# Dense node attention with the sources on the partitions, and edge counts kept by source

## What was changed

The logits are laid the other way: 125 sources on the partitions, and destinations along the row in seven strips, six of 500 and one of 125. A batch is five source tiles of one strip (5x500 numbers per partition); 35 batches make one attention. The exponent stands straight in the layout that the product with `H` needs as its weights, so the transposes and their copies go; the sum of a row comes from a column of ones in `H`. With x = s + d - m the exponent is written as exp(-relu(-(relu(0.8 s + 0.8 d) + (0.2 d - m)) - 0.2 s)): two passes of ScalarE with a bias per source, one add (VectorE, or GpSimd for batches 1 and 3 of each strip), a third pass of ScalarE for the exponent, and one product with the counts on VectorE. The maximum per destination is still taken by destination tile, from a penalty that `count_edges` now stores; d and 0.2 d - m are spread over the partitions by small products per strip. `count_edges` stores the penalty by destination and the counts by source, the second cast by GpSimd. The loops of `attend_nodes` are written out.

```diff
 def count_edges
+            def one(m, i, kept):
+                pool.wait_ge(block_kept, kept + 2)
...
+                pool.wait_ge(sources_stored[m], i * 16 + 16)
...
+                pool.tensor_copy(by_source[0:P, m], turned[:, m]).then_inc(sources_made, 1)
...
             def keeps(j, odd, i, m, blocks=TB):
                 act.wait_ge(sums_stored[m], i * 16 + 16)
+                act.wait_ge(sources_made, j + 1)
...
-                    act.activation(total[:, a * P:e * P], flip[0:GD, f % 4, 0:(e - a) * P], ACT.Copy).then_inc(flip_kept, 1)
+                    act.activation(total[:, a * P:e * P], flip[0:GD, f % 4, 0:(e - a) * P], ACT.Relu, bias=big[:, 0:1], scale=-BIG).then_inc(flip_kept, 1)
...
-                sp.dma_start(counts[bass.ds(j * GD, GD), :], total[:]).then_inc(stored, 16)
+                sp.dma_start(absent[bass.ds(j * GD, GD), :], total[:]).then_inc(stored, 16)
+                sp.wait_ge(sources_made, j + 3)
+                sp.nop(nofuse=True)
+                sp.dma_start(sources[bass.ds(j * ROWS, ROWS), :], by_source[:, m].rearrange("p h d -> p (h d)")).then_inc(sources_stored[m], 16)
 def attend_nodes
+STRIP = 4
+STRIPS = tuple((a, min(STRIP, T - a)) for a in range(0, T, STRIP))
+BATCHES = len(STRIPS) * NG
+SLOTS_E = 4
+PENS = 2
+BY_POOL = (1, 3)
...
+        def _(pool):
+            for v in range(BATCHES):
+                if pooled(v):
...
+                    pool.tensor_tensor(slot(v), slot(v), across[:, n % 2, 1, 0:wide_of].unsqueeze(1).to_broadcast([P, GT, wide_of]),
+                                       ALU.add).then_inc(added_by_pool, 1)
...
+            for v in range(BATCHES):
+                n, b = strip_of(v)
+                if v + 1 < BATCHES and not pooled(v + 1):
+                    adds(v + 1)
+                weigh(v)
+                if n and b == 0:
+                    outs(n - 1)
+                for t in MAXIMA[v]:
+                    maximum(t)
...
+            def lifts(v):
...
+                for k in range(GT):
+                    t = b * GT + k
+                    last = act.activation(slot(v)[:, k], across[:, n % 2, 0, 0:STRIPS[n][1] * P], ACT.Relu, bias=s_high[:, t:t + 1], scale=0.8)
+                last.then_inc(lifted, 1)
+
+            def exponents(v):
...
+                for k in range(GT):
+                    t = b * GT + k
+                    act.activation(slot(v)[:, k], slot(v)[:, k], ACT.Relu, bias=s_low[:, t:t + 1], scale=-1.0).then_inc(bounded, 1)
+                act.wait_ge(bounded, (v + 1) * GT)
+                act.activation(slot(v), slot(v), ACT.Exp, scale=-1.0).then_inc(raised, 1)
...
+            for v in range(BATCHES):
+                n, b = strip_of(v)
+                coming = b == NG - 2 and n + 1 < len(STRIPS)
+                if coming:
+                    turned_rows(n + 1)
+                exponents(v)
+                if coming:
+                    rows_across(n + 1)
+                if v + 2 < BATCHES:
+                    lifts(v + 2)
...
+            for v in range(BATCHES):
+                n, b = strip_of(v)
+                first, tiles = STRIPS[n]
+                coming = b == 2 and n + 1 < len(STRIPS)
+                if coming:
+                    turn(n + 1)
+                pe.wait_ge(weighed, v + 1)
+                for a in range(tiles):
...
+                    for k in range(GT):
+                        last = pe.matmul(acc[:, a, 0:C + 1], slot(v)[:, k, a * P:(a + 1) * P], H[:, b * GT + k, 0:C + 1],
+                                         start=(b == 0 and k == 0), stop=(b == NG - 1 and k == GT - 1))
...
+                if coming:
+                    spreads(n + 1)
```

More of the change, by code:

```diff
@@ L722, with count_edges @@
 ROWS = 128
-def count_edges(nc, g, counts, weights, rows_of):
+def count_edges(nc, g, absent, sources, weights, rows_of):
     with Phase(nc) as ph:
@@ L768, in count_edges @@
         sums_stored = [ph.sem(f"sums_stored{m}") for m in range(2)]
+        sources_stored = [ph.sem(f"sources_stored{m}") for m in range(2)]
+        sources_made = ph.sem("sources_made")
+        passed = ph.sem("passed")
         block = ph.block()
@@ L787, in _ @@
                                         bass.IndirectOffsetOnAxis(ap=g.window_row[:, m:m + 1], axis=0)).then_inc(landed, 16)
+            pool.wait_ge(cleared, 3)
+            def one(m, i, kept):
+                pool.wait_ge(block_kept, kept + 2)
+                pool.sem_inc(passed, 1)
+                pool.wait_ge(sources_stored[m], i * 16 + 16)
+                pool.sem_inc(passed, 1)
+                pool.tensor_copy(by_source[0:P, m], turned[:, m]).then_inc(sources_made, 1)
+            with pool.Fori(0, GROUPS // 2 - 1) as i:
+                for m in range(2):
+                    one(m, i, (i * 2 + m + 1) * TB)
+            one(0, GROUPS // 2 - 1, (GROUPS - 1) * TB)
+            one(1, GROUPS // 2 - 1, BLOCKS)
         @block.vector
@@ L915, in keeps @@
                     act.wait_ge(block_used, b + 3)
-                    for out, h in ((turned, 0), (sums[0:P, m], 1)):
+                    for out, h in ((turned[:, m], 0), (sums[0:P, m], 1)):
                         last = act.activation(out[:, :, s * BLK:s * BLK + BLK].rearrange("p h (q d) -> p q h d", d=SUB),
@@ L2223, in begin, with maxima_plan, attend_nodes @@
         return begin
-def attend_nodes(nc, g, counts, XT, loads, turn, last, out):
-    W = 6
+STRIP = 4
[4 more added lines that the diff above has]
+BY_POOL = (1, 3)
+def maxima_plan():
+    plan, at = [[] for _ in range(BATCHES)], STRIPS[0][1]
+    for n, (first, count) in enumerate(STRIPS[1:]):
+        begin, end = max(n * NG - 3, 0), n * NG + 2
+        for a in range(count):
+            plan[begin + a * (end - begin) // count].append(at)
+            at += 1
+    return plan
+def attend_nodes(nc, g, absent, sources, XT, loads, turn, last, out):
+    MAXIMA = maxima_plan()
     with Phase(nc) as ph:
-        e_room = ph.sb("e_room", [128, 2, N])
-        e = e_room[0:P]
+        own = ph.sb("own", [128, 2, GT, STRIP * P])
+        spare = XT[0:P].rearrange("p h n -> p (h n)")
+        flat = [own[0:P, k].rearrange("p k n -> p (k n)") for k in range(2)]
+        flat += [spare[:, k * GT * STRIP * P:(k + 1) * GT * STRIP * P] for k in range(2)]
         taken = [0]
@@ L2248, in attend_nodes @@
             ph.sems.append(loaded)
+        room_of = own[:, 1].rearrange("p k n -> p (k n)")
+        x_tile = room(GT * KH * P).rearrange("p (k h n) -> p k h n", k=GT, h=KH)
+        wide = room(KH * P).rearrange("p (h n) -> p h n", h=KH)
         prod = room(C)
         col = room(KH)
-        wide = room(KH * P).rearrange("p (h n) -> p h n", h=KH)
-        x_tile = room(GT * KH * P).rearrange("p (k h n) -> p k h n", k=GT, h=KH)
-        H = ph.sb("H", [P, T, C + 1])
+        H = ph.sb("H", [P, T, C + 2])
         S = ph.sb("S", [P, N])
[L2255 to L2266, removed]
+        seen = ph.sb("seen", [P, N], BF16)
+        pen = ph.sb("pen", [128, PENS, N], BF16)
+        count = ph.sb("count", [128, SLOTS_E, GT, GT * GD], U16)
+        s_high = ph.sb("s_high", [P, T])
+        s_low = ph.sb("s_low", [P, T])
+        d_of = ph.sb("d_of", [P, T])
+        top = ph.sb("top", [P, T])
+        both = ph.sb("both", [P, 2, 2, STRIP])
+        rows8 = ph.sb("rows8", [2 * STRIP, P])
+        pick = ph.sb("pick", [2 * STRIP, 2 * STRIP, P])
+        across = ph.sb("across", [P, 2, 2, STRIP * P])
+        den = ph.sb("den", [P, STRIP])
+        acc = ph.psum("acc", [P, STRIP, 512])
+        spread = ph.psum("spread", [P, 2, 512])
+        small = ph.psum("small", [P, 512])
+        fifth = ph.psum("fifth", [P, 512])
         folded = ph.sem("folded")
@@ L2272, in attend_nodes @@
         h_kept = ph.sem("h_kept")
-        pen_made = ph.sem("pen_made")
+        columns_ready = ph.sem("columns_ready")
+        column_step = ph.sem("column_step")
+        pen_ready = [ph.sem(f"pen_ready{k}") for k in range(PENS)]
+        count_ready = [ph.sem(f"count_ready{k}") for k in range(SLOTS_E)]
         masked = ph.sem("masked")
[L2275 to L2278, removed]
+        peak_step = ph.sem("peak_step")
@@ L2279, in attend_nodes @@
+        both_ready = ph.sem("both_ready")
+        both_turned = ph.sem("both_turned")
+        turned_kept = ph.sem("turned_kept")
+        spread_ready = ph.sem("spread_ready")
+        across_kept = ph.sem("across_kept")
+        lifted = ph.sem("lifted")
+        added = ph.sem("added")
+        added_by_pool = ph.sem("added_by_pool")
+        bounded = ph.sem("bounded")
         raised = ph.sem("raised")
         weighed = ph.sem("weighed")
-        run_turned = ph.sem("run_turned")
-        run_kept = ph.sem("run_kept")
@@ L2283, in attend_nodes @@
-        run_used = ph.sem("run_used")
-        den_ready = ph.sem("den_ready")
+        e_used = ph.sem("e_used")
+        acc_done = ph.sem("acc_done")
+        out_step = ph.sem("out_step")
         acc_free = ph.sem("acc_free")
         block = ph.block()
```

(274 more changed lines are left out.)

123 lines of the change are left out of this document (33 added, 90 removed).

## The computation

```
h = x @ W
s = h @ a_src
d = h @ a_dst
alpha = leaky_relu(s[src] + d[dst], 0.2)
m = segment_max(alpha, dst)
ex = exp(alpha - m[dst])
denom = segment_sum(ex, dst)
out = segment_sum(h[src] * (ex / (denom[dst] + 1e-16))[:, None], dst) + b
```

## Baseline

| | |
|---|---|
| time, median of 3 runs | 5445.54 us (5423.8 to 5453.86) |
| profiled execution: own time, span | 5455.61 us, 5453.9 us |
| TensorE, matmuls | 4165.4 us busy, 76% of the span |
| VectorE | 2418.6 us, 44% |
| ScalarE | 1983.2 us, 36% |
| GpSimd | 821.4 us, 15% |
| granted TensorE clock, mean | 0.875 of full speed |

### Profiler output for the unedited kernel

The page is one execution under the profiler, slowest core; times in us unless marked ns, Lnnn a source line. Parts: engine busy times, 40 slices in busy tenths (PEclk is TensorE's granted clock), DMA queues, the critical chain, the costliest instruction groups (busy, mean ns, idle before and its releaser), DMA issues. The chain is left out here.

```text
span 5453.9 us, 81192 instructions
## 1 busy us (share of the span) xinstructions
PE 4165.4 (76%) x24539; PEld 3659.7 (67%) x24540; DVE 2418.6 (44%) x4231; ACT 1983.2 (36%) x3279; POOL 821.4 (15%) x798
## 2 busy tenths in 40 slices
PE   2466767676474996695899899899399969789576
PEld 2355656575354984484787788688299859789454
DVE  4334445887433003213797797697511140110323
ACT  1322331587131014242665566566243310210322
POOL 1455754000350000121000000000122200000001
PEclk9677878899697998797999999899599979999788
DMA  4323332344134311132111111110222133233000
GB/s 144 98 82 86 106 85 54 126 180 163 54 103 131 150 75 32 62 101 74 45 57 40 47 58 38 50 58 36 65 69 84 50 127 150 78 134 150 19 18 25
DMA packets 171637, 450.49 MB, mean 83 GB/s; under 512 B 26533, under 2 KB 110989, under 8 KB 155150
## 3 DMA queue, kind: packets, MB, share of 16 engines
q1 hardware_dynamic: 135502, 351.88, 18.2%
q0 software_dynamic: 36032, 97.42, 6.3%
HBM read 352.96 MB, written 106.48 MB: 84 GB/s over the span
## 5 line engine op out<-in xcount | busy, mean ns | idle before, releaser
L2493 PE MATMUL p_acc<-p_H,p_eT 125*125 125x256 f32 x3750 | 823.5, 378 | 0.0
L2493 PEld LDWEIGHTS p_acc<-p_H,p_eT 125*125 125x125 f32 x3750 | 695.2, 187 | 106.0
L1122 POOL DMA_INDIRECT p_message<-edge_table,p_index x425 | 466.8, 1098 | 312.3 <-PE p_acc L1335 190.7
L2040 DVE TENSOR_REDUCE p_mean<-F 128x1 f32<-128x3125 f32 x10 | 34.0, 3403 | 931.1 <-PEq L89 931.1
L1335 PE MATMUL p_acc<-p_message,p_spread 125*125 125x260 f32 x1666 | 422.4, 420 | 29.7 <-issue 28.6
L1794 ACT ACTIVATE p_hid<-p_up,p_b1s 128x125 f32<-128x125 f32 x764 | 271.7, 366 | 406.7 <-PE p_up L1770 331.3
L1770 PEld LDWEIGHTS p_up<-p_xT,p_w1s 128*128 128x128 f32 x3056 | 378.0, 200 | 54.4 <-issue 38.9
L1770 PE MATMUL p_up<-p_xT,p_w1s 128*128 128x125 f32 x3056 | 387.0, 284 | 33.6 <-issue 15.3
L1335 PEld LDWEIGHTS p_acc<-p_message,p_spread 125*125 125x125 f32 x1666 | 345.9, 209 | 98.3 <-issue 32.0
L1778 PE MATMUL p_down<-p_w2s,p_hid 128*125 128x256 f32 x1528 | 363.9, 387 | 19.2 <-ACT p_hid L1794 18.2
L2416 ACT ACTIVATE p_eT<-p_turned 125x500 f32<-125x500 f32 (+1 forms) x525 | 251.4, 539 | 203.4 <-PE p_turned L2486 186.8
(11 more groups left out here) (480 smaller groups left out, 6929.9 us busy)
## 6 DMA issues: line engine op xcount, KB each, us to landing
sums_first<-edge_sums SPq DMA_DIRECT2D x48, 1250.0 KB
p_second<-edge_sums SPq DMA_DIRECT2D x48, 1250.0 KB, 6.6
p_count<-edge_counts SPq DMA_DIRECT2D x75, 762.9 KB
edge_sums<-p_sums SPq DMA_DIRECT2D x32, 1250.0 KB, 4.5
edge_counts<-p_total SPq DMA_DIRECT2D x32, 610.4 KB
p_w1s<-in_L_ffn_W SPq DMA_DIRECT2D x16, 1024.0 KB
p_got<-made SPq DMA_DIRECT2D x25, 560.0 KB
p_dst_all<-dst_row SPq DMA_DIRECT2D x25, 531.2 KB
```

What stands on the lines that cost most here:

```text
L1122: pool.indirect_dma_start(message[:, m, k, :], None, table, bass.IndirectOffsetOnAxis(ap=index[:, m, k:k + 1], axis=0)).then_inc(landed[m] ...
L2040: then(dve.tensor_reduce(mean[:, h:h + 1], F[:, h], AX_X, ALU.add))
L2493: last = pe.matmul(acc[:, s, 0:C], eT[:, r % 4, a % 4], H[:, a, 0:C], start=(a == 0), stop=(a == T - 1))
```

## Timing with the edit

Slower: a run takes 2.6% more time than it did.

The changed kernel takes 5589.9 us, median of 10 runs (5572.72 to 5617.65), against 5454.38 us for the kernel before in the same comparisons: a ratio of 1.0264, 95% interval 1.0236 to 1.0291, slower by 2.6%. The profiled execution took 5587.42 us, its span is 5585.8 us.

What follows compares the result with a forecast made beforehand. ScalarE and TensorE were taken to share the limit, about 45 us a strip; strips make 310 us against 341.6. After queueing, attentions save 50 us in all, count_edges costs some 10: 5405 us, range 5320 to 5500.

Steps and rivals of the forecast that it cites:

- That TensorE bounds the old tiles and the transposes go: Attention tiles before the change: TensorE busy 341.0 of 341.6 us; 67 us an attention are transposes, which go.
- That a row of 500 with a bias takes about 0.62 us on ScalarE among neighbours: ScalarE's passes in the attention: 0.83 ns a number plus about 0.11 us overhead per row, some 0.62 us with a bias.
- That GpSimd's adds cost 10 to 15 us of queueing in an attention: Attention: VectorE about 40 us a strip, GpSimd two adds of 5.3 us; queueing behind them costs some 10 to 15 us.
- strongest way to slower: VectorE and GpSimd hold each other up: casts add about 115 us to count_edges, the attention gains nothing, 5560 us.
- That waiting for the spread costs 4 us a strip: Attention: once a strip ScalarE waits some 4 us for the spread, behind batch 2's products in TensorE's order.
- That the rest of a strip is 45 us: Attention: ScalarE and TensorE share the limit, about 45 us a strip, before the wait for the spread.
- That the start stays at 47 to 60 us: Start of an attention: stays near 47 to 60 us.
- That `count_edges` costs 10 us: count_edges: the added cast, the second store and the larger clears cost some 10 us.
- its six waits of 4 us: Attention: ScalarE's wait of some 4 us for the spread, in each of the six strips of 49 us.
- the forecast gain of 17 us: Each attention: 15 to 20 us saved, 50 in all three.

## Afterwards

### Why the prediction was wrong

The forecast was 5405 us, faster; measured were 5589.9. The kernel was slower because VectorE and GpSimd held each other up in the attention: with every add moved to VectorE the three attentions took 1240.4 us instead of 1353.2 (1235.6 before the change), and with GpSimd then adding, at the same points, numbers that nobody reads, they took 1362.5. Most of the rest is the loop of `count_edges`, which grew by 20.1 us.

- *That TensorE bounds the old tiles and the transposes go:* right. TensorE was busy 341.0 of 341.6 us in the tiles of an attention; afterwards its large products stand alone.
- *That a row of 500 with a bias takes about 0.62 us on ScalarE among neighbours:* right; five take 3.11 us, 0.62 each. The Trainium skill (ScalarE: Activation LUTs, What ACT_TABLE_LOAD costs) says that a bias from a per-partition pointer adds about 93 ns and that neighbours overlap by about as much. The trace agrees: pieces of 500 in `count_edges` took 0.685 us with a bias and 0.599 without, and the five rows, 0.697 us each, overlap by 0.09.
- *That GpSimd's adds cost 10 to 15 us of queueing in an attention:* the step that failed. The time of VectorE and of GpSimd was each counted by itself, with some queueing. In the trace they wait for each other: a 4-column step of VectorE took 5.30 us instead of 0.16, until GpSimd's add ended, and an add of GpSimd that came behind a step of VectorE took 8.39 us instead of 5.5. It cost 112.8 / 3 = 37.6 us an attention, even net of the adds that VectorE takes on without GpSimd. The Trainium skill (SBUF — State Buffer, SBUF: two separate sides) says that a VectorE instruction with two SBUF inputs and a GpSimd instruction that reads SBUF lock one shared port pair, and that whoever starts first has it for the whole instruction. The steps of the attention agree: the 4-column step ended at 2727.85 us and GpSimd's add, begun 0.55 us before it, at 2727.84. The loop of `count_edges` agrees only in part: GpSimd's cast, 2.27 us by itself, lasted 5.06 us from 1152.47 on, and the four steps of VectorE that began behind it, without a gap, kept their plain lengths. The prediction named this holding up as its strongest way to slower, at 5560 us; that the time came near it is luck, for it laid 115 us on the loop of `count_edges`, which grew by 20.1, and nothing on the attentions, which grew by 117.6.
- *That waiting for the spread costs 4 us a strip:* right. Moving the spread (the small products that lay d and 0.2 d - m over the partitions) into the middle of a batch took the strip from 63.2 to 59.0 us, and from 54.0 to 50.0 without GpSimd's adds.
- *That the rest of a strip is 45 us:* too little; 50.0 remained with all adds on VectorE and the spread in the middle of a batch. The tiles of an attention then took 312.8 us, where the forecast without its six waits of 4 us comes to 286: 27 more. The large products took 284.5 us instead of 274.5; the spreads and turned rows, 12.3 us on TensorE that overlap these a little, had been left out; and TensorE stood idle for 18.3 us, mostly for VectorE's product with the counts, where 286 leaves it 11.5.
- *That the start stays at 47 to 60 us:* a little too low; the first product came after 62.6 us, against 55.4 before.
- *That `count_edges` costs 10 us:* too little; its loop grew by 20.1. The penalty with a bias takes seven pieces of ScalarE 3.77 us instead of 3.14 in each of 32 groups, and VectorE waits 0.93 us for the cast. Without the cast the loop became 0.1 us shorter, without the bias 5.3. So taking either one away does not bring the 20.1 us back; whether both together do, or the second store has a part, stays open.

Per attention: the forecast gain of 17 us, less 25 more for the two engines, less 27 for the strip and 7 at the start, is a loss of 42; measured are 39.2. The new layout itself does gain: with all adds on VectorE and the spread in the middle of a batch the kernel took 5397.11 us, 1.1% faster than before.

### What to carry to other kernels

Before giving part of VectorE's elementwise work to GpSimd, where VectorE's steps read two tiles from SBUF, add the two engines' times as if they were one engine, to be on the safe side: here two adds on GpSimd saved VectorE 5.5 us a strip, and an inner strip was 9.2 us longer for it (63.2 against 54.0). A step of a few columns that stands in a chain can be held as long as a large one: 5.30 us for 4 columns here. A small product that another engine waits for belongs inside TensorE's long batch and not behind it; here that was worth 4 us of 54.

### What the runs showed of the hardware that was not expected

- Where VectorE and GpSimd hold each other up, the wait is counted into the duration of the one that waits, so it shows in the length of the row and not in the idle time: GpSimd's cast of 2500 numbers ranged from 2.27 to 5.14 us, median 5.06; VectorE's steps of at most 4 columns from 0.15 to 5.3 us.
- While VectorE ran without a gap, it was GpSimd that waited: the cast of 5.06 us outlasted four steps of VectorE that began behind it and were not slowed; the next, which came after VectorE's first gap, took 1.35 us instead of 0.42.
- TensorE's pauses cost again in its clock: batches of the large products that followed 7.95 and 3.61 us of idle time took 10.43 and 10.63 us at a granted clock of 0.85 and 0.84, between its two levels (1.2 and 2.4 GHz), one that followed 1.56 us took 8.92 at 1.00, the upper level. Over three attentions these products took 902.8 us in the changed kernel and 861.8 with all adds on VectorE and the spread in the middle of a batch, 13.7 us less in each attention.
